# An adaLN feed-forward with MX-rounded operands: Silu and gate product over two PSUM banks at once

## The chip, the cores and the metric

One core of one Trainium2 chip. The metric is the device time of one execution in microseconds (us), lower is better; each kernel is given by the median of several runs. The engines go by the profile's short names: PE (TensorE matmuls), PEld (its weight loads), DVE (VectorE), ACT (ScalarE), POOL (GpSimd) and SP (SyncE), whose queue issues the DMAs.

## What is computed

The input x is 128 batches of 32 x 512, in float32. A small network on cond (three 128-wide layers, two GELUs, a softmax over 8 experts) gives each batch its own 32 x 32 mixing matrix and a bias. Then comes a gated feed-forward in which both operands of every product are rounded in groups of 32 along the contracted axis:

```python
def mx_qdq(x):                      # groups of 32
    amax = max(abs(group))
    scale = exp2(floor(log2(amax)) - 7)
    q = round_to_4bit_exponent_3bit_mantissa(group / scale)
    return q * scale

c = einsum('boi,bih->boh', agg_w, x) + agg_b[:, :, None]
g = mx_qdq(c) @ mx_qdq(w_gate).T    # 4096 rows, 512 -> 1376
u = mx_qdq(c) @ mx_qdq(w_up).T
out = x + mx_qdq(silu(g) * u) @ mx_qdq(w_down).T   # 1376 -> 512
```

## The kernel before

**Tiles.** The 4096 rows are 32 tiles of 128 rows (4 batches each). The units of rounding (`UNITS`, L25) are, in this order, the row blocks of gate and up weights (w0 to w3), one unit x0 with the mixed input of tiles 0 to 3, w4, w5, then the four row blocks of the down weights (d0 to d3) mixed with tiles 0 and 1, and then tiles 2 to 31 alone. `p` is a unit's number: tile t is unit t + 11 from t = 2, d3 is unit 12, tile 2 is unit 13. A tile's unit holds its hidden values (1376 columns) and, through tile 27 (`has_x`, L35), also the mixed input of the tile four further on (512 columns), so 1888 columns in all.

**Rounding a unit.** DVE takes the group maxima (`maxima`, L483), ACT makes three sets of exponents of them (`scales`, L343, L346, L350), POOL (for some units POOL and DVE) scales up (`scaled_up`, L205), DVE clips and casts to fp8 (`round8`, L498), ACT casts back to bf16 (`convert`, L358), DVE scales down (`scale_down`, L508), and SP issues a DMA transpose (`turn`: wT L250, wdT L253, QT L261), from whose result PE multiplies.

**A tile on PE** (L647 to L655). `gate_up(j, s)` for the slices s = 0, 1, 2 of 512, 512 and 352 columns: each has 4 matmuls into its bank of G and 4 into its bank of U (L626). Then `mix(j + 4)`, the mixing product of the tile four ahead, into bank CP (L602, through tile 27), then `down(j - 3)`, 11 matmuls into bank Y (L639). PSUM's 8 banks are G0 to G2, U0 to U2, Y and CP. `gate_up(j, s)` waits until the gate product of tile j - 1, slice s, is done (`mul_r`). `down(j)` waits for the transpose of tile j and until DVE has added tile j - 1's result (`add_x`, L521), for Y is one bank. `down(0)` also waits for the transpose of d3.

**The order on ACT and DVE is written out by hand**, and each engine does its instructions in that order, so a wait holds up all that stands behind it. In the round of tile t (unit p) it is:

- ACT: silu(t, 0), convert(p - 2), silu(t, 1), silu(t, 2), `evict_mixed(t + 4)` (L385), scales(p). Where the unit before was no tile (tiles 0, 1 and 2), no convert stands between the first two Silus.
- DVE: add_x(t - 4), gate(t, 0), scale_down(p - 2), gate(t, 1), gate(t, 2), maxima(p), scale_up(p - 1) where DVE has a part in it, round8(p - 1). Add_x begins with tile 4.
- POOL: the first 512 columns of a unit after the round8 of the unit before; the other 1376 after the scale_down of the unit before.
- SP: the store of tile t - 4, an input load every fourth tile, turn(p - 2).

At the end DVE runs scale_up(42), round8(42), scale_down(41), add_x(28), scale_down(42), and then the last three add_x as PE gives them.

`silu(t, s)` (L390) waits for slice s on PE (`gu_r`), reads G[s] and writes its columns of S; `gate(t, s)` (L515) waits for it (`silu_r`) and multiplies by U[s].

Of the kernel before, what the change touches and what calls it, by code (L numbers as in the profile page):

```python
# [4 lines left out]
P = 128  # L5
GROUP = 32
B, C, D = 128, 32, 512
# [10 lines left out]
XH = D + F  # L18
SLICES = [512, 512, 352]
OFF = [0, 512, 1024]  # L20
QMAX = 240.0
AHEAD = 4
FIRST = 4
# [61 lines left out]
def adaln_mx_ffn(nc, x, cond, W0, b0, W1, b1, W2, b2, cw, cb, wg, wu, wd, out):  # L85
    f32, bf16, f8 = mybir.dt.float32, mybir.dt.bfloat16, mybir.dt.float8e4
    i32, i16 = mybir.dt.int32, mybir.dt.int16
    ALU, ACT, AX = mybir.AluOpType, mybir.ActivationFunctionType, mybir.AxisListType
# [4 lines left out]
    with ExitStack() as ctx:  # L93
# [3 lines left out]
        def pb(name, shape, dt):  # L97
            return ctx.enter_context(nc.psum_tensor(name, shape, dt))
# [15 lines left out]
        S = sb("S", [P, 3, WIDE], f32)  # L114
# [36 lines left out]
        bd = sb("bd", [P, TILES, P], f32)  # L151
        abias = sb("abias", [P, TILES], f32)

        G = [pb(f"G{n}", [P, 512], f32) for n in range(3)]
        U = [pb(f"U{n}", [P, 512], f32) for n in range(3)]
        Y = pb("Y", [P, 512], f32)
        CP = pb("CP", [P, 512], f32)
        MIXED = (CP, G[0], G[1], G[2])
# [35 lines left out]
        def upper(ap):  # L194
            return ap.bitcast(i16).rearrange("p (n two) -> p n two", two=2)[:, :, 1]

        def hidden(t, s):
            return S[:, t % 3, D + OFF[s]:D + OFF[s] + SLICES[s]]

        def x_tile(t):  # L200
            return X[:, t % XRING, :]
# [130 lines left out]
        @block.scalar  # L332
        def _(act):
            act.dma_start(condn[:, :], cond).then_inc(cond_in, 16)
            act.dma_start(w0s[:, :], W0).then_inc(mlp_in[0], 16)
            act.dma_start(b0c[:, :], b0.rearrange("(p a) -> p a", a=1)).then_inc(mlp_in[0], 16)
            act.dma_start(w1s[:, :], W1).then_inc(mlp_in[1], 16)
            act.dma_start(b1c[:, :], b1.rearrange("(p a) -> p a", a=1)).then_inc(mlp_in[1], 16)

            def scales(p):  # L340
                g = width(p) // GROUP
                act.wait_ge(max_r, p + 1)
                act.activation(ex[:, p % 2, 0:g], upper(am[:, p % 2, 0:g]), ACT.Relu, bias=ex_bias[:, 0:1],  # L343
                               scale=1.0 / 128).then_inc(ex_r, 1)
                act.wait_ge(ex_r, p + 1)
                act.activation(inv[:, p % 2, 0:g].bitcast(i32), ex[:, p % 2, 0:g], ACT.Identity,  # L346
                               bias=inv_bias[:, 0:1], scale=-float(1 << 23)).then_inc(inv_r, 1)
                if p >= 3:
                    act.wait_ge(down_r, p - 2)
                act.activation(sc[:, p % 3, 0:g, :].bitcast(i16), ex[:, p % 2, 0:g].unsqueeze(2).broadcast_to([P, g, 2]),  # L350
                               ACT.Identity, bias=sc_bias[:, 0:1], scale=128.0).then_inc(sc_r, 1)

            def convert(p):
                w = width(p)
                act.wait_ge(round_r, p + 1)
                if p >= 2:
                    act.wait_ge(down_r, p - 1)
                act.activation(q16[:, p % 2, 0:w], q8[:, p % 2, 0:w], ACT.Copy).then_inc(conv_r, 1)  # L358

            def gelu(n):  # L360
                act.wait_ge(mlp_pe, n + 2)
                act.activation((h0T, h1T)[n][:, :], Y[:, 0:P], ACT.Gelu, bias=(b0c, b1c)[n][:, 0:1]).then_inc(mlp_act, 1)

            def exponentials():
                act.wait_ge(logit_r, 3)
                act.activation(eatt[:, :], logit[:, :], ACT.Exp, accum_out=esum[:, 0:1]).then_inc(exp_r, 1)

            def diagonals():
                act.wait_ge(bd_zero, 2)
                act.wait_ge(mlp_pe, 6)  # L370
                for bl in range(BT):
                    rows = slice(C * bl, C * bl + C)
                    to = bd[rows, :, rows].rearrange("p t (q o) -> p o q t", q=OQ)
                    for n in range(2):
                        act.activation(to[:, 4 * n:4 * n + 4, :, :],
                                       U[n][rows, :].rearrange("p (o q t) -> p o q t", q=OQ, t=TILES),
                                       ACT.Copy).then_inc(bd_r, 1)
                act.activation(abias[:, :], Y[:, 0:TILES], ACT.Copy).then_inc(bd_r, 1)  # L378

            def evict_mixed(i):  # L380
                to = S[:, 2, i * D:(i + 1) * D] if i < FIRST else S[:, (i - AHEAD) % 3, 0:D]
                if i == 0:
                    act.wait_ge(bd_r, 2 * BT + 1)
                act.wait_ge(mix_r, i + 1)
                act.activation(to, (MIXED[i] if i < FIRST else CP)[:, :], ACT.Identity,  # L385
                               bias=abias[:, i:i + 1]).then_inc(c_r, 1)

            def silu(t, s):
                act.wait_ge(gu_r, 3 * t + s + 1)
                act.activation(hidden(t, s), G[s][:, 0:SLICES[s]], ACT.Silu).then_inc(silu_r, 1)  # L390

            act.wait_ge(pick_r, 3)
            scales(0)
            gelu(0)
            gelu(1)
            scales(1)
            convert(0)
            exponentials()
            scales(2)
            convert(1)  # L400
            diagonals()
            scales(3)
            convert(2)
            for i in range(FIRST):
                evict_mixed(i)
            scales(4)
            convert(3)
            for p in range(5, LASTP + 1):
                if is_tile(p):
                    t = UNITS[p][1]  # L410
                    silu(t, 0)
                    if is_tile(p - 1):
                        convert(p - 2)
                    silu(t, 1)
                    silu(t, 2)
                    if has_x(p):
                        evict_mixed(t + AHEAD)
                    scales(p)
                else:
                    if is_tile(p - 1):  # L420
                        convert(p - 2)
                    scales(p)
                    convert(p - 1)
            convert(LASTP - 1)
            convert(LASTP)
# [3 lines left out]
        def _(dve):  # L429
# [39 lines left out]
            def maxima(p):  # L469
                kind, n = UNITS[p]  # L470
                if kind == "w":
                    dve.wait_ge(w_in[n % 3], weight_loads(n))
                elif kind == "d":
                    dve.wait_ge(d_in[n], 16)
                elif kind == "x":
                    dve.wait_ge(c_r, FIRST)
                else:
                    if has_x(p):
                        dve.wait_ge(c_r, n + AHEAD + 1)
                    dve.wait_ge(mul_r, 3 * (n + 1))  # L480
                if p >= 2:
                    dve.wait_ge(ex_r, p - 1)
                dve.tensor_reduce(am[:, p % 2, 0:width(p) // GROUP], groups(values(p)), AX.X, ALU.max,  # L483
                                  apply_absolute_value=True).then_inc(max_r, 1)
# [25 lines left out]
                                  sc[:, p % 3, 0:g, :].unsqueeze(2).broadcast_to([P, g, 16, 2]),  # L510
                                  ALU.mult).then_inc(down_r, 1)

            def gate(t, s):
                dve.wait_ge(silu_r, 3 * t + s + 1)
                dve.tensor_tensor(hidden(t, s), hidden(t, s), U[s][:, 0:SLICES[s]], ALU.mult).then_inc(mul_r, 1)  # L515

            def add_x(t):
                dve.wait_ge(y_r, t + 1)
# [20 lines left out]
            for p in range(4, LASTP + 1):  # L539
                if is_tile(p):  # L540
                    t = UNITS[p][1]
                    if t >= AHEAD:
                        add_x(t - AHEAD)
                    gate(t, 0)
                    scale_down(p - 2)
                    gate(t, 1)
                    gate(t, 2)
                    maxima(p)
                    scale_up(p - 1)
                    round8(p - 1)  # L550
                else:
                    maxima(p)
                    scale_up(p - 1)
                    round8(p - 1)
                    scale_down(p - 2)
# [10 lines left out]
        def _(pe):  # L566
# [27 lines left out]
            def mix(i):  # L594
                if i == 0:
                    pe.wait_ge(bd_r, 2 * BT + 1)
                if i % 4 == 0:
                    c = i // 4
                    pe.wait_ge(x_in[c % 4], 16 * (c // 4 + 1))
                if i > FIRST:  # L600
                    pe.wait_ge(c_r, i)
                pe.matmul((MIXED[i] if i < FIRST else CP)[:, :], bd[:, i, :], x_tile(i),  # L602
                          start=True, stop=True).then_inc(mix_r, 1)

            def turned(p):
# [1 line left out]

            def gate_up(j, s):
                if j:
                    pe.wait_ge(mul_r, 3 * (j - 1) + s + 1)  # L610
                if s == 0 and j == 0:
                    turned(AT["x", 0])
                    turned(AT["w", 1])
# [70 lines left out]
```

## Time and profile before

| | us |
|---|---|
| median of 3 runs (363.66 to 367.46) | 364.89 |
| the profiled execution's own time | 366.56 |
| its span, from first to last instruction | 364.8 |
| PE busy | 278.6 (76%) |
| DVE busy | 271.9 (75%) |
| ACT busy | 195.4 (54%) |
| POOL busy | 127.0 (35%) |

The mean granted clock of TensorE is 0.905 of full speed. Busy time counts an engine's instructions and not its waits. The span starts at 0; the profiled execution took 1.76 us more than its span. In the rows below a shape such as 128x1888 is partitions x elements; the time in brackets is the engine's idle time ahead of an instruction, and what ended it. The durations of matmuls are modelled, their start times are not.

### The profile page before, as it was taken

To read this page: it belongs to the slowest core of one execution; us is meant where nothing else is said; L and a number is where in the kernel's file an instruction comes from. 1 tells how busy PE (TensorE), PEld (TensorE's weight loads), DVE (VectorE), ACT (ScalarE), POOL (GpSimd) and SP (SyncE) were. 2 spreads that over 40 slices of the span, in tenths; PEclk is the share of its full clock that TensorE was granted. 3 is DMA by queue.
4 is the path that set the end of the run, shared out by engine and by line. 5 is a ranking of instruction groups with operands and counts; after the bars stand their busy time and mean duration, and the time that the engine had idled before them with its cause. 6 is when DMAs were issued, how large, how long until landed. Compare 5 with 4: busy or idle time off the path is not lost.

```text
span 364.8 us, 3640 instructions
## 1 busy us (share of the span) xinstructions
PE 278.6 (76%) x1212; PEld 130.6 (36%) x1212; DVE 271.9 (75%) x287; ACT 195.4 (54%) x317; POOL 127.0 (35%) x78
## 2 busy tenths in 40 slices
PE   1104500349449699999999999999999999999675
PEld 1104200114113244444444444444544444444221
DVE  2891099926888477888887888888788888789831
ACT  3624945534465166665666665566665566654510
POOL 6220222311131333354444345444345435334200
PEclk9999675558687899999999999999999999999958
DMA  7779219990314234555494357537434543435251
GB/s 228 216 255 226 86 31 252 294 252 2 75 37 75 45 77 113 123 165 109 108 193 118 84 140 165 112 86 206 103 85 95 112 97 84 111 84 122 68 137 60
DMA packets 94499, 45.87 MB, mean 126 GB/s; under 512 B 82640, under 2 KB 83024, under 8 KB 94480
## 3 DMA queue, kind: packets, MB, share of 16 engines
q1 hardware_dynamic: 93760, 45.44, 50.9%
q10 hardware_dynamic: 720, 0.20, 0.2%
q8 instruction: 10, 0.16, 0.2%
q14 instruction: 9, 0.07, 0.1%
HBM read 17.18 MB, written 8.39 MB: 70 GB/s over the span
## 4 chain that ended last, share of the span: by engine, by line
PE 62%; DVE 3%; issue 1%; DMA 1%; ACT 1%; POOLq 1%; DVEq 0%
PE Y L639 22%; PE G L626 17%; PE U L626 17%; PE CP L602 6%; DMA wdT<-d 1%; DVE yo L521 1%; ACT q L358 1%; DVE q L498 1%; POOLq L93 1%; DVE d L508 0%; DVE S L205 0%; DVE dnat L205 0%; DVE S L515 0%; DVE am L483 0%; DVEq L506 0%
## 5 line engine op out<-in xcount | busy, mean ns | idle before, releaser
L205 POOL TENSOR_TENSOR S<-S,inv 128x1376 f32<-128x1376 f32 (+3 forms) x58 | 105.5, 1818 | 165.5 <-DVE d L508 92.7
L626 PE MATMUL G<-wT,QT 128*128 128x512 bf16 x336 | 118.7, 357 | 0.0
L626 PE MATMUL U<-wT,QT 128*128 128x512 bf16 x336 | 118.2, 357 | 0.0
L639 PE MATMUL Y<-wdT,QT 128*128 128x512 bf16 (+1 forms) x352 | 86.8, 398 | 10.6 <-DVE yo L521 6.8
L483 DVE TENSOR_REDUCE am<-S 128x59 f32<-128x1888 f32 (+2 forms) x33 | 68.0, 2060 | 20.5 <-ACT S L385 17.9
L358 ACT ACTIVATE q<-q 128x1888 bf16<-128x1888 fp8e4 (+3 forms) x43 | 72.8, 1692 | 14.5 <-DVE q L498 14.5
L515 DVE TENSOR_TENSOR S<-S,U 128x512 f32<-128x512 f32 (+1 forms) x96 | 57.8, 627 | 17.5 <-ACT S L390 14.1
L508 DVE TENSOR_TENSOR d<-q,sc 128x1888 bf16<-128x1888 bf16 (+3 forms) x43 | 46.9, 1091 | 28.9 <-ACT q L358 27.1
L390 ACT ACTIVATE S<-G 128x512 f32<-128x512 f32 (+1 forms) x96 | 52.2, 549 | 21.8 <-PE U L626 19.1
L343 ACT ACTIVATE ex<-am,ex_bias 128x59 int16<-128x59 int16 (+3 forms) x43 | 14.8, 343 | 86.1 <-DVE am L483 85.8
L639 PEld LDWEIGHTS Y<-wdT,QT 128*128 128x128 bf16 (+1 forms) x352 | 35.4, 101 | 65.2 <-issue 29.2
L626 PE MATMUL G<-wT,XT 128*128 128x512 bf16 (+1 forms) x48 | 22.7, 475 | 39.9 <-DMA XT<-d 23.7
L626 PEld LDWEIGHTS U<-wT,QT 128*128 128x128 bf16 x336 | 32.8, 98 | 34.2
L626 PEld LDWEIGHTS G<-wT,QT 128*128 128x128 bf16 x336 | 32.8, 98 | 34.1
L602 PE MATMUL CP<-X,bd 128*128 128x512 f32 x58 | 31.0, 617 | 8.0 <-ACT abias L378 8.0
L498 DVE TENSOR_SCALAR q<-S 128x1888 fp8e4<-128x1888 f32 (+2 forms) x33 | 36.5, 1106 | 0.2
L521 DVE TENSOR_TENSOR yo<-X,Y 128x512 f32<-128x512 f32 x32 | 21.8, 680 | 14.7 <-PE Y L639 14.7
L385 ACT ACTIVATE S<-CP,abias 128x512 f32<-128x512 f32 x29 | 19.9, 687 | 10.3 <-PE CP L602 10.2
L626 PEld LDWEIGHTS G<-wT,XT 128*128 128x128 bf16 x48 | 5.8, 121 | 51.9 <-DMA XT<-d 24.5
L205 POOL TENSOR_TENSOR wnat<-wnat,inv 128x1024 f32<-128x1024 f32 (+1 forms) x6 | 10.9, 1824 | 37.5 <-ACT inv L346 24.5
L626 PE MATMUL U<-wT,XT 128*128 128x512 bf16 (+1 forms) x48 | 22.5, 473 | 0.0
L350 ACT ACTIVATE sc<-ex,sc_bias 128x118 int16<-128x118 int16 (+3 forms) x43 | 16.0, 372 | 0.0
(61 smaller groups left out, 128.4 us busy)
## 6 DMA issues: line engine op xcount, KB each, us to landing
X<-in_x_dram SPq DMA_DIRECT2D x8, 1024.0 KB, 5.7
out_dram<-yo SPq DMA_DIRECT2D x32, 256.0 KB, 2.0
dnat<-in_L_ffn_w_down_dram SPq DMA_DIRECT2D x4, 688.0 KB, 5.3
wnat<-in_L_ffn_w_gate_dram SPq DMA_DIRECT2D x4, 512.0 KB, 6.5
wnat<-in_L_ffn_w_up_dram SPq DMA_DIRECT2D x4, 512.0 KB, 7.3
wnat<-in_L_ffn_w_gate_dram SPq DMA_DIRECT2D x2, 256.0 KB, 3.0
wnat<-in_L_ffn_w_up_dram SPq DMA_DIRECT2D x2, 256.0 KB, 4.0
QT<-d SPq DMA_TRANSPOSE x32, 4.1
```

What stands on the lines that cost most here:

```text
L205: return eng.tensor_tensor(v, v, inv[:, p % 2, first:last].unsqueeze(2).broadcast_to([P, last - first, GROUP]), ALU.mult)
L358: act.activation(q16[:, p % 2, 0:w], q8[:, p % 2, 0:w], ACT.Copy).then_inc(conv_r, 1)
L385: act.activation(to, (MIXED[i] if i < FIRST else CP)[:, :], ACT.Identity, bias=abias[:, i:i + 1]).then_inc(c_r, 1)
L390: act.activation(hidden(t, s), G[s][:, 0:SLICES[s]], ACT.Silu).then_inc(silu_r, 1)
L483: dve.tensor_reduce(am[:, p % 2, 0:width(p) // GROUP], groups(values(p)), AX.X, ALU.max, apply_absolute_value=True).then_inc(max_r, 1)
L498: dve.tensor_scalar(q8[:, p % 2, 0:width(p)], values(p), QMAX, -QMAX, ALU.min, ALU.max, saturate=False).then_inc(round_r, 1)
L508: dve.tensor_tensor(d16[:, p % 2, 0:width(p)].rearrange(split, j=16, k=2), q16[:, p % 2, 0:width(p)].rearrange(split, j=16, k=2), sc[:, p ...
L515: dve.tensor_tensor(hidden(t, s), hidden(t, s), U[s][:, 0:SLICES[s]], ALU.mult).then_inc(mul_r, 1)
L521: dve.tensor_tensor(yo[:, t % 2, :], x_tile(t), Y[:, :], ALU.add).then_inc(sum_r, 1)
L602: pe.matmul((MIXED[i] if i < FIRST else CP)[:, :], bd[:, i, :], x_tile(i), start=True, stop=True).then_inc(mix_r, 1)
L626: last = pe.matmul(bank[:, 0:w], xk, wT[:, m * DC + k, OFF[s]:OFF[s] + w], start=(k == 0), stop=(k == DC - 1))
L639: last = pe.matmul(Y[:, :], QT[0:n, j % 3, DC + c, :], wdT[0:n, c, :], start=(c == 0), stop=(c == FC - 1))
```

## The change

The first two slices of G get one tensor of two PSUM banks (GA), the third keeps a bank (GB), and likewise U (UA, UB). PE still writes one bank at a time, in the same order. Silu and gate product become two instructions a tile in place of three: the first over the 1024 columns of slices 0 and 1, the second over the 352 of slice 2. The first Silu waits for slice 1 (`gu_r` at 3t + 2), the second for slice 2. PE's slices 0 and 1 both wait for the first gate product of the tile before, slice 2 for the second. In the written order silu(t, 1) and gate(t, 1) now stand for slice 2 and stay where they were; silu(t, 2) and gate(t, 2) are gone.

```diff
+HALVES = [1024, 352]
...
-        G = [pb(f"G{n}", [P, 512], f32) for n in range(3)]
-        U = [pb(f"U{n}", [P, 512], f32) for n in range(3)]
+        GA, UA = pb("GA", [P, 1024], f32), pb("UA", [P, 1024], f32)
+        GB, UB = pb("GB", [P, 512], f32), pb("UB", [P, 512], f32)
+        G = [GA[:, 0:512], GA[:, 512:1024], GB[:, :]]
+        U = [UA[:, 0:512], UA[:, 512:1024], UB[:, :]]
+        GH, UH = (GA, GB), (UA, UB)
...
-        def hidden(t, s):
-            return S[:, t % 3, D + OFF[s]:D + OFF[s] + SLICES[s]]
+        def hidden(t, half):
+            return S[:, t % 3, D + 1024 * half:D + 1024 * half + HALVES[half]]
...
-            def silu(t, s):
-                act.wait_ge(gu_r, 3 * t + s + 1)
-                act.activation(hidden(t, s), G[s][:, 0:SLICES[s]], ACT.Silu).then_inc(silu_r, 1)
+            def silu(t, half):
+                act.wait_ge(gu_r, 3 * t + half + 2)
+                act.activation(hidden(t, half), GH[half][:, 0:HALVES[half]], ACT.Silu).then_inc(silu_r, 1)
...
                     silu(t, 1)
-                    silu(t, 2)
...
-                    dve.wait_ge(mul_r, 3 * (n + 1))
+                    dve.wait_ge(mul_r, 2 * (n + 1))
...
-            def gate(t, s):
-                dve.wait_ge(silu_r, 3 * t + s + 1)
-                dve.tensor_tensor(hidden(t, s), hidden(t, s), U[s][:, 0:SLICES[s]], ALU.mult).then_inc(mul_r, 1)
+            def gate(t, half):
+                dve.wait_ge(silu_r, 2 * t + half + 1)
+                dve.tensor_tensor(hidden(t, half), hidden(t, half), UH[half][:, 0:HALVES[half]],
+                                  ALU.mult).then_inc(mul_r, 1)
...
                     gate(t, 1)
-                    gate(t, 2)
...
-                    pe.wait_ge(mul_r, 3 * (j - 1) + s + 1)
+                    pe.wait_ge(mul_r, 2 * (j - 1) + s // 2 + 1)
```

The eviction and the mixing product name their bank's columns (`[:, 0:512]`) and do the same as before.

## Rows read from the trace of the kernel before

**Rows 1.** A stretch: length, busy (instructions) of PE, PEld, DVE, ACT, POOL; PEclk, DMA, GB/s

```profile
121.70:338.00 216.30, 216.30 (x1014) 102.91 (x1015) 177.84 (x191) 129.36 (x216) 93.88 (x52) 0.99 0.49 114
```

**Rows 2.** Groups by line and shape: busy us, mean ns of one, idle before

```profile
L515 DVE TENSOR_TENSOR S<-S,U 128x512 f32<-128x512 f32 x64 | 43.7, 683 | 13.3 <-ACT S L390 10.0
L390 ACT ACTIVATE S<-G 128x512 f32<-128x512 f32 x64 | 37.7, 592 | 11.8 <-PE U L626 9.1
...
L515 DVE TENSOR_TENSOR S<-S,U 128x352 f32<-128x352 f32 x32 | 16.4, 514 | 4.2 <-ACT S L390 4.2
L390 ACT ACTIVATE S<-G 128x352 f32<-128x352 f32 x32 | 14.8, 463 | 10.0 <-PE U L626 10.0
...
L205 DVE TENSOR_TENSOR wnat<-wnat,inv 128x1024 f32<-128x1024 f32 x5 | 6.6, 1315 | 0.0
```

**Rows 3.** Timeline of one tile in the middle: start us, us, engine, line, op

```profile
204.56 0.38 PE L626 MATMUL G<-wT,QT 128*128 128x512 bf16 x1
...
206.98 1.77 ACT L358 ACTIVATE q<-q 128x1888 bf16<-128x1888 fp8e4 x1
...
207.80 0.38 PE L626 MATMUL U<-wT,QT 128*128 128x512 bf16 x1
...
208.84 1.14 DVE L508 TENSOR_TENSOR d<-q,sc 128x1888 bf16<-128x1888 bf16 x1 [1.03 <-ACT q L358]
...
209.89 1.11 DVE L515 TENSOR_TENSOR S<-S,U 128x512 f32<-128x512 f32 x2
...
210.12 2.51 POOL L205 TENSOR_TENSOR S<-S,inv 128x1376 f32<-128x1376 f32 x1 [2.55 <-DVE d L508]
...
211.10 2.12 DVE L483 TENSOR_REDUCE am<-S 128x59 f32<-128x1888 f32 x1
...
212.44 0.38 PE L626 MATMUL G<-wT,QT 128*128 128x512 bf16 x1
...
213.13 1.13 DVE L498 TENSOR_SCALAR q<-S 128x1888 fp8e4<-128x1888 f32 x1
213.25 0.35 ACT L343 ACTIVATE ex<-am,ex_bias 128x59 int16<-128x59 int16 x1 [2.30 <-DVE am L483]
...
213.88 0.38 ACT L350 ACTIVATE sc<-ex,sc_bias 128x118 int16<-128x118 int16 x1
...
214.18 0.68 DVE L521 TENSOR_TENSOR yo<-X,Y 128x512 f32<-128x512 f32 x1
```

**Rows 4.** The transposes into QT, from their issue on SyncE's queue

```profile
DMA to landing us min/median/max: 3.5/4.1/6.1
```

**Rows 5.** Timeline of the start-up, tiles 2 and 3, engine by engine

```profile
108.35 1.42 ACT L390 ACTIVATE S<-G 128x512 f32<-128x512 f32 x3
...
109.70 0.61 PE L626 MATMUL G<-wT,XT 128*128 128x512 bf16 x1 [5.16 <-DVE S L515]
...
115.49 0.38 PE L626 MATMUL U<-wT,XT 128*128 128x512 bf16 x1
...
117.12 0.88 DVE L508 TENSOR_TENSOR d<-q,sc 128x1376 bf16<-128x1376 bf16 x1 [0.88 <-issue]
...
121.66 4.22 PE L639 MATMUL Y<-wdT,QT 128*128 128x512 bf16 x11 [3.74 <-DMA wdT<-d]
```

**Rows 6.** Timeline of the end, tiles 30 and 31, engine by engine

```profile
332.21 0.38 PE L626 MATMUL U<-wT,QT 128*128 128x512 bf16 x1
...
338.42 1.34 ACT L358 ACTIVATE q<-q 128x1376 bf16<-128x1376 fp8e4 x1
...
339.24 0.38 PE L626 MATMUL U<-wT,QT 128*128 128x512 bf16 x1
...
339.85 0.88 DVE L508 TENSOR_TENSOR d<-q,sc 128x1376 bf16<-128x1376 bf16 x1 [0.61 <-ACT q L358]
...
340.87 2.51 POOL L205 TENSOR_TENSOR S<-S,inv 128x1376 f32<-128x1376 f32 x1 [4.52 <-DVE d L508]
...
348.28 4.85 PE L639 MATMUL Y<-wdT,QT 128*128 128x512 bf16 x11 [5.09 <-DVE yo L521]
```

More of the change, by code:

```diff
@@ L384, in evict_mixed @@
                 act.wait_ge(mix_r, i + 1)
-                act.activation(to, (MIXED[i] if i < FIRST else CP)[:, :], ACT.Identity,
+                act.activation(to, (MIXED[i] if i < FIRST else CP)[:, 0:512], ACT.Identity,
                                bias=abias[:, i:i + 1]).then_inc(c_r, 1)
-            def silu(t, s):
-                act.wait_ge(gu_r, 3 * t + s + 1)
-                act.activation(hidden(t, s), G[s][:, 0:SLICES[s]], ACT.Silu).then_inc(silu_r, 1)
+            def silu(t, half):
+                act.wait_ge(gu_r, 3 * t + half + 2)
+                act.activation(hidden(t, half), GH[half][:, 0:HALVES[half]], ACT.Silu).then_inc(silu_r, 1)
             act.wait_ge(pick_r, 3)
@@ L601, in mix @@
                     pe.wait_ge(c_r, i)
-                pe.matmul((MIXED[i] if i < FIRST else CP)[:, :], bd[:, i, :], x_tile(i),
+                pe.matmul((MIXED[i] if i < FIRST else CP)[:, 0:512], bd[:, i, :], x_tile(i),
                           start=True, stop=True).then_inc(mix_r, 1)
```

## The prediction

> **What bounds the kernel now.** I read the table of stretches first, for it shows where PE is the pace. From 121.70 to 338.00 us PE is busy 216.30 of 216.30 us at clock 0.99 [rows 1]: tiles 4 to 31 start without a gap. Then I read one such tile on the timeline. PE starts the next tile 7.88 us later (204.56 to 212.44), and ACT, DVE and POOL only have to keep up [rows 3]. The two ends are different. PE stands idle 3.74 us before its first down product at 121.66, waiting for the transpose of d3 [rows 5], and 5.09 us before down(29) at 348.28, which waits for DVE [rows 6]. So the change costs what it costs at these two ends, and in the middle only what is over the slack.
>
> **The new instructions.** No row has a Silu of 1024 columns. From 592 ns for 512 and 463 for 352 [rows 2] a column costs 0.81 ns, so 1024 take 0.592 + 0.413 = 1.00 us. The gate product, by 683 and 514 ns, takes 0.683 + 0.541 = 1.22 us. Three Silus in a row take 1.42 us [rows 5] against a sum of 1.65, so neighbours overlap by 0.11, and what follows the big Silu starts 0.90 after it. The DVE pair takes 1.11 against 1.20 [rows 3]: overlap 0.08, step 1.14. The bounds: a Silu over two banks costs no less than one of 512 (0.59) and, as nearest row above, two of 512 (1.18); the gate product no less than 0.68 and, by the SBUF product of 1024 columns beside a busy POOL, 1.32 [rows 2]. I take the values by slope, as the two shapes of the same instruction are nearest. What is saved on an engine is small: two Silus occupy 1.07, the new one 1.00; two gates 1.28, the new one 1.22.
>
> **The middle: hidden.** Let s be the start of the first Silu. It now waits for slice 1: 207.80 + 0.38 + 0.04 = 208.22 [rows 3]. The convert behind it starts at s + 0.90 and, at 1.77, ends at s + 2.67. Scale_down follows 0.09 later (206.98 + 1.77 to 208.84), at s + 2.76, and takes 1.14. The small gate starts 1.05 after it (208.84 to 209.89), s + 3.81, and ends s + 4.32. Maxima begin 0.10 later, s + 4.42, and end s + 6.54. The exponents start 0.03 later, the last of them 0.63 after the first (213.25 to 213.88) with 0.38, so ACT is free at s + 7.48 to 7.58 [rows 3]. The next Silu is due at s + 7.88: 0.30 to 0.40 us of slack, thin. With the upper bound of the Silu, 0.18 more, it still holds. The other covers:
> - PE's next tile starts at 212.44 = s + 4.22, and the big gate is done at s + 1.03 + 1.22 = s + 2.25. If that cover were gone, PE would wait for every microsecond over.
> - POOL starts 0.14 after scale_down's end (209.98 to 210.12), s + 4.04, and ends s + 6.55. Round8 starts there in place of 213.13, add_x 1.05 later and ends at s + 8.31 [rows 3]; the next big gate is due at s + 8.91.
> - The transpose is issued at s + 3.92, lands 4.1 us later and reaches PE 0.1 later [rows 4], s + 8.12. The down product that needs it starts 11 matmuls of 0.216 before the next tile, that is 1.84 after the next s: s + 9.72. With the longest landing of 6.1 it is 0.4 late; that goes with an input load, of which four fall into the middle: 0 to 1.6 us, and I take 0, for most land in 4.1.
>
> So 24 tiles of the middle cost nothing. In the last tiles, without the mixing product, the tile is 7.03 us (332.21 to 339.24) [rows 6], the down product is due at s + 7.03 + 1.84 - 0.85 = s + 8.02 (0.85 is what the tile is shorter by), and the transpose at s + 8.12: 0.1 us, once.
>
> **The start-up: +2.4 us.** At tiles 1 and 2 all slices are ready while ACT is still converting, and three Silus run behind it (108.35, 1.42 us [rows 5]; the same a round earlier). The first gate ends later by 0.41 (Silu) and 0.54 (gate): 0.95. Behind scale_down the pair of 1.11 is one of 0.51, so the maxima and the whole round shift by 0.95 - 0.60 = 0.35. Tile 2 starts its round 0.35 late, and PE, which waits for its first gate, begins tile 3 at 109.70 + 0.35 + 0.95 = 111.00. Slice 1 of tile 3 was done at 115.49 + 0.38, so now 117.17. Here the order on ACT bites: silu(3, 0) waits for slice 1, and convert(12), the last weight unit d3, is queued behind it. Before, the Silu needed slice 0 only and was out of the way. Now it starts at 117.21, the convert at 118.11, with 1.34 it ends at 119.45, and scale_down starts at 119.54 in place of 117.12 [rows 5]. That is +2.42, and behind scale_down stand the transpose of d3 and down(0): 121.66 becomes 124.08. From there the middle is a shifted copy.
>
> **The end: +2.1 us.** Slice 1 of tile 31 is done at 339.24 + 0.38; the first Silu starts at 339.66, the convert at 340.56 in place of 338.42, with 1.34 it ends at 341.90, and scale_down starts at 341.99 in place of 339.85 [rows 6]: +2.14. Maxima now run from 343.41 to 345.00, and POOL, released by scale_down (339.85 + 0.88 to 340.87), ends at 343.01 + 2.51 = 345.52 and is still last ahead of round8. All up to add_x(28) and down(29) hangs on that, so 348.28 becomes 350.42, and the last three down products follow as they are.
>
> **Sum.** 2.42 + 0.1 + 2.14 = 4.65 us on the profiled execution: 366.56 + 4.65 = 371.2. That execution is 1.67 above the median of the runs; on the median it is 364.89 + 4.65 = 369.5 us, 1.3% more.
>
> **Two rules weighed.** PE's full row [rows 1] may hide room: its 512-column matmuls stand 0.216 us apart. The Trainium skill (Perfetto Trace Analysis, Identifying the Most-Contended Engine) warns that a matmul's busy share is no measure of headroom, and that the share of weight loads is better; here that is 102.91 of 216.30, or 48%. By the busy share PE is at its peak, by this rule it may not be. The start times decide for me: from 204.56 to 207.80 there are 15 distances, each 0.216 [rows 3], the same beside quite different work of ACT and DVE. The second rule speaks for the change: the Trainium skill (VectorE: DVE Perf Modes, The TRN2 errata) says that VectorE and ScalarE pay a fixed cost per instruction and that large tiles pay it once. The trace agrees on the fixed part (592 ns for 512 columns, of which 413 go by columns). By it the kernel would gain, which is rival C.
>
> **Rivals.**
> - **A, the clock comes back sooner.** PE's first 12 matmuls of tile 3 run at the lower of the clock's two levels, 1.2 GHz in place of 2.4, with twice the distance, 0.43 us (the 5.79 us from the first start to the sixteenth [rows 5] are 12 x 0.43 + 3 x 0.216). At the high level slice 1 would be done 2.5 us sooner, the Silu would be no later than the round8 that the convert needs anyway, and the start-up would cost 0.35 only: 364.89 + 0.35 + 0.1 + 2.14 = 367.5. For it: where the level rises is not fixed by the kernel. Against it: PE is idle ahead of tile 3 as before, 1.3 us longer even.
> - **B, the slack in the middle is not there.** If a two-bank Silu, or the work beside it, costs more than 0.35 us over my sum, each of 24 tiles pays the rest. At 0.6 more: 24 x 0.25 = 6 us, 375.5. For it: 0.30 is thin. Against it: the upper row of the Silu takes only 0.18.
> - **C, faster: ACT and DVE are the real pace.** If PE's full row were only matmuls stretched between waits, what counts is their occupancy, and each tile saves 0.07 on ACT and 0.06 on DVE: 32 x 0.13 = 4.2 us, 360.7. It decides if PE's matmuls in the middle move closer together than 0.216 us. Against it: the even distance, and DVE is idle 1.03 ahead of scale_down.
> - **D, the transposes are late behind input loads.** 4 x 0.4 on top of the forecast: 371.1. Against it: the load, too, is issued later by what add_x is.
>
> **How the numbers follow.** The forecast gets 0.62, A 0.19, B 0.06, C 0.04, D 0.09. About 1% (3.6 us) is what a measurement of this kernel can tell from no change. The forecast is 1.0 us above that line; moving the rise of the clock at either end by a microsecond moves it by half of one, so part of it, 0.07, falls within 1%. Slower: 0.55 + 0.06 + 0.09 = 0.70; within 1%: 0.19 + 0.07 = 0.26; faster: 0.04. The range goes from below A, with the 1 us that these clock steps give, 366.5, over D with the Silu's and gate's upper bounds at three places (0.28 each, some 1.5 with the clock), 373.0. B and C stay outside.
>
> **What would show it.** Right: 96 Silus become 64, of 1.00 and 0.46 us; PE without a gap from about 124 us for 216 us; the idle time ahead of down(0) near 5 us and ahead of down(29) near 7.2; in the middle the first Silu starts 0.04 after slice 1, with ACT idle 0.3 to 0.4 ahead of it; scale_down 3.9 us behind the Silu's start at its end. Wrong: waits of PE for DVE or DMA in the middle (B, D), tile 3 at the high level throughout (A), a tile below 7.88 us (C).

## The result and the profile after

The kernel after took 371.38 us in the median (370.01 to 374.19, 4 runs), the kernel before beside it 365.41 (363.66 to 367.46, 4 runs): ratio 1.0171, 95% interval 1.0089 to 1.0253. It is slower, by about 6 us. The forecast was 4.65 us more, 369.5 us and 1.3%, and 371.38 lies within the stated range. The profiled execution took 370.88 us, 4.3 us more than that of before; its span is 368.9. Here and below a median is of all executions of a kernel, and a ratio leaves out the slow ones, over 1.5% above the fastest of the same kernel.

A profile is one execution, and executions of one kernel here lie 4 to 8 us apart (the kernel before, in 29 runs on one chip: 361.72 to 369.73). So I compare stretches between marks inside a profile, and never the ends of two spans.

First the groups by line and shape of the kernel after (busy us, mean ns of one, idle before), which answer to [rows 2]:

```profile
L518 DVE TENSOR_TENSOR S<-S,UA 128x1024 f32<-128x1024 f32 x32 | 39.1, 1221 | 31.3 <-ACT S L394 31.3
...
L394 ACT ACTIVATE S<-GA 128x1024 f32<-128x1024 f32 x32 | 32.7, 1023 | 21.9 <-PE UA L629 21.0 <-remote 0.9
...
L518 DVE TENSOR_TENSOR S<-S,UB 128x352 f32<-128x352 f32 x32 | 16.4, 513 | 2.2 <-ACT S L394 2.2
...
L394 ACT ACTIVATE S<-GB 128x352 f32<-128x352 f32 x32 | 14.6, 456 | 3.7 <-PE UB L629 3.7
```

The two-bank Silu takes 1023 ns and the gate product 1221, against 1.00 and 1.22 us forecast. Two Silus of 512 columns held ACT 1.07 us.

The timeline of one tile in the middle, which answers to [rows 3]:

```profile
203.97 1.02 ACT L394 ACTIVATE S<-GA 128x1024 f32<-128x1024 f32 x1 [0.28 <-PE UA L629]
...
204.89 1.77 ACT L362 ACTIVATE q<-q 128x1888 bf16<-128x1888 fp8e4 x1
...
206.75 1.14 DVE L511 TENSOR_TENSOR d<-q,sc 128x1888 bf16<-128x1888 bf16 x1 [0.50 <-ACT q L362]
...
207.81 0.51 DVE L518 TENSOR_TENSOR S<-S,UB 128x352 f32<-128x352 f32 x1
...
208.03 2.51 POOL L209 TENSOR_TENSOR S<-S,inv 128x1376 f32<-128x1376 f32 x1 [3.01 <-DVE d L511]
...
208.20 0.38 PE L629 MATMUL GA<-wT,QT 128*128 128x512 bf16 x1
...
208.41 2.12 DVE L486 TENSOR_REDUCE am<-S 128x59 f32<-128x1888 f32 x1
...
210.57 1.15 DVE L501 TENSOR_SCALAR q<-S 128x1888 fp8e4<-128x1888 f32 x1
...
211.19 0.38 ACT L354 ACTIVATE sc<-ex,sc_bias 128x118 int16<-128x118 int16 x1
...
211.63 0.68 DVE L525 TENSOR_TENSOR yo<-X,Y 128x512 f32<-128x512 f32 x1
...
211.85 1.02 ACT L394 ACTIVATE S<-GA 128x1024 f32<-128x1024 f32 x1 [0.28 <-PE UA L629]
```

The next tile starts 7.88 us after the one before, as it did. The order of the forecast is there: convert 0.92 behind the Silu's start, scale_down at + 2.78 (forecast 2.76), small gate at + 3.84 (3.81), maxima at + 4.44 (4.42), and the last exponents free ACT just in time. ACT is idle 0.28 us ahead of the next Silu (0.30 to 0.40 forecast). POOL ends at 210.54, and round8 starts at 210.57, just behind it. The maxima end at 210.53, and in the kernel before round8 started 0.09 us ahead of their end [rows 3], so POOL holds it up by some 0.1 us.

The start-up, tiles 2 and 3, answers to [rows 5]:

```profile
109.70 1.01 ACT L394 ACTIVATE S<-GA 128x1024 f32<-128x1024 f32 x1
...
112.02 0.61 PE L629 MATMUL GA<-wT,XT 128*128 128x512 bf16 x1 [5.97 <-DVE S L518]
...
117.60 1.02 ACT L394 ACTIVATE S<-GA 128x1024 f32<-128x1024 f32 x1 [0.91 <-PE UA L629]
...
118.52 1.34 ACT L362 ACTIVATE q<-q 128x1376 bf16<-128x1376 fp8e4 x1
...
119.95 0.87 DVE L511 TENSOR_TENSOR d<-q,sc 128x1376 bf16<-128x1376 bf16 x1
...
124.49 4.00 PE L642 MATMUL Y<-wdT,QT 128*128 128x512 bf16 x9 [4.88 <-DMA wdT<-d]
```

Silu(3, 0) waits for slice 1 and starts at 117.60; the convert behind it starts 0.92 later; scale_down(12) starts at 119.95, and PE waits 4.88 us ahead of down(0) in place of 3.74.

The end answers to [rows 6]:

```profile
326.28 2.51 POOL L209 TENSOR_TENSOR S<-S,inv 128x1376 f32<-128x1376 f32 x1 [3.00 <-DVE d L511]
...
328.82 1.14 DVE L501 TENSOR_SCALAR q<-S 128x1888 fp8e4<-128x1888 f32 x1 [0.63 <-POOL S L209]
...
329.88 0.68 DVE L525 TENSOR_TENSOR yo<-X,Y 128x512 f32<-128x512 f32 x1
...
330.70 2.54 PE L642 MATMUL Y<-wdT,QT 128*128 128x512 bf16 x11 [0.31 <-DVE yo L525]
...
343.76 1.02 ACT L394 ACTIVATE S<-GA 128x1024 f32<-128x1024 f32 x1 [0.76 <-PE UA L629]
...
344.68 1.34 ACT L362 ACTIVATE q<-q 128x1376 bf16<-128x1376 fp8e4 x1
...
346.11 0.87 DVE L511 TENSOR_TENSOR d<-q,sc 128x1376 bf16<-128x1376 bf16 x1
...
354.48 1.87 PE L642 MATMUL Y<-wdT,QT 128*128 128x512 bf16 x4 [7.19 <-DVE yo L525]
```

The last four rows are the forecast's: Silu, convert, scale_down(40) 2.35 us after the Silu's start, and 7.19 us of idle PE ahead of down(29) in place of 5.09. The first four are not. In the round of tile 28 round8 waits 0.63 us for POOL, so add_x(25) comes late, and PE, in tile 29, waits for it ahead of down(26).

The table has the marks of all runs, in us, each a difference of two start times on the timeline. "To scale_down" goes from PE's first matmul of tile 1 to scale_down(12); "tiles" from PE's first matmul of tile 4 to that of tile 31; "to down" from there to down(29); "last" from down(29) to the end of the last addition.

| kernel | to scale_down | tiles | to down | last |
|---|---|---|---|---|
| before | 32.46 | 210.28 | 12.28 | 13.97 |
| after | 34.30 | 210.98 | 14.38 | 11.93 |
| e1, the whole change again | 34.96 | 211.27 | 14.39 | 12.08 |
| e2, start-up alone | 35.21 | 210.93 | 12.28 | 11.73 |
| e3, middle alone | 32.51 | 210.62 | 12.83 | 14.16 |
| e4, end alone | 32.47 | 210.74 | 14.39 | 11.47 |
| e5, two-bank tensors alone | 32.52 | 210.67 | 12.28 | 11.60 |
| e6, the late wait alone | 32.62 | 210.77 | 13.96 | 12.39 |
| e7, whole change, new order | 31.94 | 210.28 | 12.78 | 12.38 |
| e8, three instructions, new order | 32.02 | 210.28 | 12.95 | 12.39 |
| e9, whole change, filler on ACT | 34.69 | 215.37 | 14.39 | 11.59 |
| e10, whole change, matmuls in the gaps | 34.20 | 210.75 | 14.38 | 10.08 |
| e11, before, matmuls in the gaps | 32.52 | 210.68 | 12.29 | 10.89 |
| e12, whole change, both | 31.94 | 210.28 | 12.78 | 10.08 |

The third column hardly moves for a kernel. "Last" does: 11.60 and 13.97 for two kernels that differ in nothing there. "Tiles" holds up to 0.7 us of matmuls at the low clock level in tile 4 (e2). "To scale_down" is 32.46 to 32.52 wherever tiles 0 to 3 are as before. With two instructions there and the old order it goes by how many matmuls of tile 3 run at the low level: 8, 9, 11, 12 and 13 of them in e10, after, e9, e1 and e2, and 34.20, 34.30, 34.69, 34.96 and 35.21 us.

Two stretches stand in no column. From scale_down(12) to PE's first matmul of tile 4, which takes in down(0), it is 8.61 us in the kernel before and 9.18 in the kernel after. These 0.57 us are no wait but down(0) itself, 4.06 us from its start to tile 4 before and 4.64 after, and the two-bank tensors alone (e5), with all waits of the kernel before, have 4.65 too. And from PE's first matmul of tile 0 to that of tile 1, where PE also waits for the transposed weights, the profiles have 12.6 to 15.7 us, whatever the kernel.

### The profile page after: what moved, and what is told of

It is laid out like the page before. It is cut to its first block, busy times and chain, and to the rows that moved or that the text cites. A ratio compares the mean times of both kernels' runs of the same rounds, so it can differ in the third digit from the quotient of the medians.

```text
span 368.9 us, 3553 instructions
## 1 busy us (share of the span) xinstructions
PE 275.2 (75%) x1189; PEld 130.1 (35%) x1212; DVE 272.2 (74%) x255; ACT 187.9 (51%) x285; POOL 127.0 (34%) x78
## 4 chain that ended last, share of the span: by engine, by line
PE 61%; DVE 5%; issue 2%; ACT 2%; POOL 1%; DMA 1%; POOLq 1%; DVEq 0%
PE Y L642 20%; PE UA L629 13%; PE GA L629 13%; PE CP L605 6%; PE GB L629 4%; PE UB L629 4%; ACT q L362 1%; DVE S L518 1%; POOL S L209 1%; DMA wdT<-d 1%; DVE yo L525 1%; DVE q L501 1%; DVE S L209 1%; ACT S L394 1%; DVE d L511 1%
## 5 line engine op out<-in xcount | busy, mean ns | idle before, releaser
L629 PE MATMUL UA<-wT,QT 128*128 128x512 bf16 x220 | 83.3, 379 | 0.4
L629 PE MATMUL GA<-wT,QT 128*128 128x512 bf16 x217 | 82.4, 380 | 0.1
L518 DVE TENSOR_TENSOR S<-S,UA 128x1024 f32<-128x1024 f32 x32 | 39.1, 1221 | 31.3 <-ACT S L394 31.3
L629 PE MATMUL GA<-wT,XT 128*128 128x512 bf16 x32 | 16.5, 516 | 40.0 <-DMA XT<-d 23.8
L394 ACT ACTIVATE S<-GA 128x1024 f32<-128x1024 f32 x32 | 32.7, 1023 | 21.9 <-PE UA L629 21.0
L629 PE MATMUL GB<-wT,QT 128*128 128x352 bf16 x112 | 33.8, 312 | 0.2
L629 PE MATMUL UB<-wT,QT 128*128 128x352 bf16 x112 | 33.8, 313 | 0.0
L629 PEld LDWEIGHTS GA<-wT,QT 128*128 128x128 bf16 x224 | 21.9, 98 | 26.9 <-issue 0.5
L629 PEld LDWEIGHTS UA<-wT,QT 128*128 128x128 bf16 x224 | 21.9, 98 | 26.7 <-issue 0.3
L629 PEld LDWEIGHTS GA<-wT,XT 128*128 128x128 bf16 x32 | 4.0, 124 | 49.3 <-DMA XT<-d 24.7
```

The costliest lines, as they stand in the source:

```text
L394: act.activation(hidden(t, half), GH[half][:, 0:HALVES[half]], ACT.Silu).then_inc(silu_r, 1)
L518: dve.tensor_tensor(hidden(t, half), hidden(t, half), UH[half][:, 0:HALVES[half]], ALU.mult).then_inc(mul_r, 1)
L629: last = pe.matmul(bank[:, 0:w], xk, wT[:, m * DC + k, OFF[s]:OFF[s] + w], start=(k == 0), stop=(k == DC - 1))
```

## The experiments

The first four ran on one chip: the whole change once more, and its parts. The next four ran on a second chip and the last four on a third, each beside the kernel before (medians 366.17, 366.48 and 366.12 us), so runs of different groups are best compared by their ratios. T1 to T6 are the theories named in the expectations. For the parts, the number of instructions was made a choice of each tile:

```diff
+def merged(t):
+    return t < 4             # e2; 4 <= t < 28 in e3; t >= 28 in e4; True in e1
+def parts(t):
+    return [(0, 2), (2, 3)] if merged(t) else [(0, 1), (1, 2), (2, 3)]
```

**The whole change again.** 

> The whole change once more, beside its parts on one chip. Theory T1 (the price is paid at the two ends, where the first Silu waits for slice 1 and a convert stands behind it): +4.2 to +6.0 us, ratio 1.012 to 1.017, and equal to the sum of the start-up alone, the middle alone and the end alone. Rival T2 (each of the 32 tiles pays a little): the same total, but spread 4/24/4 over the three parts.

372.16 us (370.42 to 373.31), ratio 1.0176 (1.0130 to 1.0223), +6.4 us. The size of the loss holds.

**The start-up alone.** 

> Two instructions a tile only in tiles 0 to 3, three in all others. T1: +2.4 us as forecast, or +1.8 us as the trace after suggests (scale_down(12) 1.8 us late once the drift ahead of it is taken off), so ratio 1.005 to 1.007; idle time ahead of down(0) near 4.9 us in place of 3.7. T2: 4/32 of 6 us, +0.75 us, ratio 1.002.

368.21 us, ratio 1.0047 (1.0010 to 1.0083), +1.7 us. Scale_down(12) comes 2.7 us later than in the kernel before. "Tiles" is 0.65 longer, all of it in tile 4 at the low level, and down(29) comes as before. T2's 0.75 us is inside the interval too, but not in the marks.

**The middle alone.** 

> Two instructions a tile only in tiles 4 to 27. T1: no change (within 0.5 us), no gap on PE, ACT idle 0.28 us ahead of each first Silu. T2: 24/32 of 6 us, +4.5 us. T3 (the saved fixed costs of ACT and DVE set the pace): 3 us faster.

369.19 us, ratio 1.0071 (1.0035 to 1.0108), +2.6 us where T1 said none. From tile 5 to tile 28 the profile has 7.88 us a tile and no gap, so T2 has no place there, and T3 falls. But the change in the middle leaves a debt. DVE in this run, tiles 27 to 30 (the profile is of the longest of the 12 executions, 370.89 us):

```profile
316.50 1.14 DVE L533 TENSOR_TENSOR d<-q,sc 128x1888 bf16<-128x1888 bf16 x1 [0.50 <-ACT q L383]
...
321.39 0.68 DVE L546 TENSOR_TENSOR yo<-X,Y 128x512 f32<-128x512 f32 x1
...
321.98 0.68 DVE L540 TENSOR_TENSOR S<-S,UA 128x512 f32<-128x512 f32 x1
...
323.56 1.14 DVE L533 TENSOR_TENSOR d<-q,sc 128x1888 bf16<-128x1888 bf16 x1 [0.89 <-issue]
...
330.57 1.14 DVE L533 TENSOR_TENSOR d<-q,sc 128x1888 bf16<-128x1888 bf16 x1 [0.85 <-issue]
```

The three-instruction tiles from 28 on take over a DVE that is late by what the two-instruction round left: add_x ends at 322.07, the gate product follows at once, and scale_down comes 7.06 and 7.01 us after the one before, while PE needs 7.03. Counted from PE's start of the tile, scale_down is 1.3 us later than in the run of two-bank tensors alone (e5, below) at tiles 28, 29 and 30. Only the shorter units of the end let DVE catch up: at tile 31 it is 0.6 late, and down(29) comes 0.55 us later (12.83 against 12.28). That is 0.55 of the 2.6 us. No other fixed mark moves; "last" is 14.16, which 13.97 of the kernel before shows too. So some 2 us of this run are not placed; the interval's low end, 1.3 us in all, leaves 0.7. The expectation of T1, no change within 0.5 us, missed.

**The end alone.** 

> Two instructions a tile only in tiles 28 to 31. T1: +2.1 us by the late scale_down(40), and 0.3 to 0.5 us more by PE waiting for add_x(25), together +2.4 to +2.6 us, ratio 1.007; scale_down(40) starts 2.1 us later behind slice 1 of tile 31. How much of it reaches the end depends on where the clock rises in the last three down products. T2: +0.75 us.

368.60 us, ratio 1.0081 (1.0044 to 1.0118), +3.0 us. Down(29) comes 2.11 us later behind tile 31, and tile 29 takes 7.50 us in place of 7.03, by the same wait of 0.31 us for add_x(25) as in the kernel after. T1 holds. The three parts add to 7.3 us against 6.4 for the whole, inside their intervals.

**Two-bank tensors with three instructions.** The merging is off (`merged` returns False), the tensors stay GA, GB, UA, UB. 

> GA, GB, UA, UB as in the change, but three Silus and three gate products a tile with the waits of before. T1: no change, ratio within 0.3% of 1, since only the tensors' names and grouping differ. If instead the layout of PSUM costs by itself, this run shows it: up to +2 us, as the middle alone (+0.7%) had no gap in its middle tiles. It also says how far a ratio of nothing lies from 1.

366.61 us, ratio 1.0009 (0.9977 to 1.0041). The layout costs nothing that shows, and a change of nothing lies within some 0.4% of 1 here.

**The late wait alone.**

```diff
-                act.wait_ge(gu_r, 3 * t + parts(t)[i][1])
+                act.wait_ge(gu_r, 3 * t + max(parts(t)[i][1], 2))
```

> Three Silus and three gate products, but the first Silu waits for slice 1 as in the change. T1 (it is the late wait with the convert behind it): about +1.7 us at the end (scale_down(40) 1.7 us later behind slice 1, for the Silu ahead of the convert is 0.4 shorter) and +0.7 us at scale_down(12), together +2.4 to +2.7 us, some half of the whole change. Rival T4 (it is the length of the two-bank instructions): no change.

368.28 us, ratio 1.0047 (1.0015 to 1.0079), +1.7 us. ACT and DVE at tile 31:

```profile
341.28 0.60 ACT L415 ACTIVATE S<-GA 128x512 f32<-128x512 f32 x1 [0.59 <-PE UA L651]
...
341.78 1.34 ACT L383 ACTIVATE q<-q 128x1376 bf16<-128x1376 fp8e4 x1
...
343.21 0.88 DVE L533 TENSOR_TENSOR d<-q,sc 128x1376 bf16<-128x1376 bf16 x1 [0.60 <-ACT q L383]
```

Scale_down(40) comes 1.93 us after the Silu's start in place of 2.35, for the Silu is 0.4 shorter, and down(29) is 1.68 us late (13.96 against 12.28), as forecast. At the start-up it is 0.1 and not 0.7: the clock rose after 9 matmuls of tile 3 and not after 12, slice 1 was done that much sooner, and the Silu waited for it only 0.32 us, where the convert of the kernel without the late wait stood 0.22 us for round8 anyway. The wait alone is worth about 1.8 of the 5 us by the marks. The rest comes only with the two-bank instructions, which stand ahead of the convert and stretch the rounds of tiles 1 and 2: from PE's first matmul of tile 1 to that of tile 3 it is 26.38 us in the kernel after and 25.05 before, 1.33 more (1.30 forecast). So T4 has its part too.

**The whole change in a new order.** Both lines move in the round of a tile, on ACT and on DVE:

```diff
-                    silu(t, 0)
                     if is_tile(p - 1):
                         convert(p - 2)
+                    silu(t, 0)
                     silu(t, 1)
...
-                    gate(t, 0)
                     scale_down(p - 2)
+                    gate(t, 0)
                     gate(t, 1)
```

> The whole change, with convert(p - 2) ahead of the first Silu on ACT and scale_down(p - 2) ahead of the first gate product on DVE. T1: the price goes: scale_down(12) 1.0 us earlier than before the change, counted from tile 0, the end 0.5 us later (maxima of tile 31 wait for the big gate product), no wait of PE for add_x(25); in all -0.5 us against before, and 4 to 5 us less than the whole change. T4 (the length of the two-bank instructions costs, in whatever order): stays 4 us above before.

365.16 us (364.02 to 368.86), ratio 0.9981 (0.9950 to 1.0011). The loss is gone. That is some 7 us below the whole change in its old order, by the ratios (0.9981 against 1.0176) and by the medians, where 4 to 5 were forecast; the two intervals leave 5 to 9. Four rows: scale_down(12), then convert(40), scale_down(40) and the maxima of tile 31:

```profile
117.52 0.88 DVE L532 TENSOR_TENSOR d<-q,sc 128x1376 bf16<-128x1376 bf16 x1 [1.47 <-ACT q L383]
...
337.94 1.34 ACT L383 ACTIVATE q<-q 128x1376 bf16<-128x1376 fp8e4 x1
...
339.36 0.88 DVE L532 TENSOR_TENSOR d<-q,sc 128x1376 bf16<-128x1376 bf16 x1 [0.94 <-issue]
...
342.49 1.59 DVE L507 TENSOR_REDUCE am<-S 128x43 f32<-128x1376 f32 x1
```

Scale_down(12) comes 31.94 us after tile 1's first matmul, against 32.52 in the run of two-bank tensors alone: 0.58 sooner. From tile 0, as in the forecast of 1.0, it is 46.55 against 47.50, or 0.95 sooner, but 0.37 of that lies ahead of tile 1, in the stretch that scatters by 3 us. Convert(40) no longer waits for slice 1. Down(29) is 0.50 us late behind tile 31, as forecast, since the maxima of tile 31 stand behind the big gate product. PE has no gap from tile 4 to tile 31.

**Three instructions in the new order.** 

> Three Silus and three gate products with the waits of before, and the same new order. T1: scale_down(12) 0.8 us earlier counted from tile 0, the end as before: -0.8 us. If this and the run with two instructions a tile come out alike within 0.5 us, the merging itself is worth nothing either way once nothing is queued behind it.

366.77 us, ratio 0.9981 (0.9943 to 1.0018). By ratio the same as with two instructions; by medians 1.6 us apart, with wider scatter (363.81 to 370.82). Down(29) is 0.67 us late where none was forecast. Merging in itself is worth nothing that can be measured, which here means less than some 2 us.

**A filler on ACT.**

```diff
                     scales(p)
+                    if 4 <= t < 28:
+                        act.activation(junk[:, :], pad[:, :], ACT.Copy)
```

> The whole change, with one more ACT copy of 576 columns (about 0.65 us, 0.55 from start to start) at the end of ACT's round in tiles 4 to 27. T1 (the slack of the loop first Silu, convert, scale_down, small gate, maxima, exponents is the 0.28 us of idle time ahead of the first Silu): each of the 24 tiles gets 0.27 us longer, 8.15 in place of 7.88, in all +6.5 us over the whole change, some +12 us over before. Rival T5 (ACT is busy for only half of the time, so it has room): no change against the whole change.

375.65 us, ratio 1.0283 (1.0246 to 1.0320): 3.5 us over the whole change by the medians, 3.9 by the ratios, where 6.5 were forecast. T5 falls: an engine idle for half of its time had no room for 0.57 us a tile. But the size was off. ACT at two tiles, and PE's first wait:

```profile
173.24 0.67 ACT L450 ACTIVATE junk<-pad 128x576 f32<-128x576 f32 x1
...
173.81 1.00 ACT L419 ACTIVATE S<-GA 128x1024 f32<-128x1024 f32 x1
...
181.30 0.67 ACT L450 ACTIVATE junk<-pad 128x576 f32<-128x576 f32 x1
...
181.87 1.00 ACT L419 ACTIVATE S<-GA 128x1024 f32<-128x1024 f32 x1
...
198.86 2.55 PE L671 MATMUL Y<-wdT,QT 128*128 128x512 bf16 x11 [0.28 <-DMA QT<-d]
```

ACT's round is 8.06 us and not 8.15: the Silu that follows straight behind overlaps the copy by 0.10. So each tile is 0.18 over PE's 7.88. PE kept 7.88 for some nine tiles nevertheless and first waited at 198.86, for the transpose: 9 x 0.18 is the 1.6 us of slack that the forecast had for the transpose. The mark "tiles" grows by 4.4 us. Up to tile 28 it is 2.7, which is 24 x 0.18 less the 1.6. Nearly all the rest comes in tiles 28 and 29, where PE alone would need 7.03 and 7.49 us (with its wait for add_x(25)) but takes 8.06 and 8.05: it waits 0.87 and 0.86 us for DVE's additions. A slack that hides a late engine in long tiles is owed back in short ones.

**Matmuls in the two gaps.** Their results are read by nobody:

```diff
+                if j == 3:
+                    pe.wait_ge(mul_r, part_count(2))
+                    for i in range(16):
+                        pe.matmul(Y[:, :], wT[:, 0, 0:P], wT[:, 1, 0:512], start=True, stop=True)
                 if j >= 3:
                     down(j - 3)
...
+            pe.wait_ge(mul_r, part_count(TILES - 1))
+            for i in range(24):
+                pe.matmul(GA[:, 0:512], wdT[:, 0, 0:P], wdT[:, 1, :], start=True, stop=True)
             for j in range(TILES - 3, TILES):
                 down(j)
```

> The whole change, with matmuls whose results nobody reads in PE's two idle times: 16 ahead of down(0) and 24 ahead of down(29). T6 (the clock's level at the ends is worth as much as the change's waits, and makes the runs scatter): down(0) takes 2.4 us in place of 4.0 to 4.7, the last three down products with their additions 10.2 us in place of 11.5 to 14.2; 3 to 5 us less than the whole change, and a smaller scatter of the runs. If the clock does not matter there: no change.

367.21 us (363.70 to 368.85), ratio 1.0019 (0.9983 to 1.0054): 5 us below the whole change by the medians, 5.7 by the ratios. The stretches of down(29) and down(30) in the kernel after (length, busy of PE, PEld, DVE, ACT, POOL, then PEclk):

```profile
354.40:358.90 4.50, 4.18 (x10) 1.45 (x11) 0.87 (x1) 0.00 (x0) 0.00 (x0) 0.57 0.95 203
...
359.70:362.30 2.60, 2.54 (x11) 1.00 (x11) 0.00 (x0) 0.00 (x0) 0.00 (x0) 1.00 0.27 101
```

and those of down(0), down(29) and down(30) here:

```profile
121.80:124.20 2.40, 2.39 (x12) 1.10 (x13) 0.18 (x1) 0.03 (x1) 1.05 (x1) 1.00 0.00 0
...
349.30:351.80 2.50, 2.48 (x11) 0.99 (x11) 0.84 (x1) 0.00 (x0) 0.00 (x0) 1.00 0.89 191
...
352.70:355.20 2.50, 2.42 (x10) 1.00 (x11) 0.00 (x0) 0.00 (x0) 0.00 (x0) 1.00 0.90 220
```

Down(0) takes 2.4 us and "last" is 10.08 us (10.2 forecast), all at the high level of the clock, where the kernel after had 0.57 in down(29). The profiled execution is the fastest of the 12, 363.70 us, so the median hides more than these rows show. The scatter did not shrink, so it comes from elsewhere as well. One place is tile 0: 12.98 us to tile 1 here at a granted clock of 0.66, and 12.62 in the run of three instructions in the new order, also profiled in its fastest execution, against 15.54 in the kernel before at 0.51. What decides between them stays open.

**The same in the kernel before**, with 13 and 18 matmuls. 

> Three Silus and three gate products as before, with 13 such matmuls ahead of down(0) and 18 ahead of down(29). T6: down(0) 2.4 us in place of 4.1, the last three down products 10.2 us; 3 to 5 us faster than before. Against the whole change with such matmuls it shows the change's price without the clock at the ends: 4.5 to 5 us.

362.13 us (361.56 to 364.89), ratio 0.9910 (0.9879 to 0.9940). The whole change with such matmuls lies 5.1 us above it (4.0 by the ratios), as forecast: that is the price of the change with most of the clock's part at the ends taken out. Not all of it is out, as the profile, of the slowest of the nine executions, shows: PE still stood idle 2.14 us ahead of down(0), which took 3.65 us from its start to tile 4 and not the 2.4 forecast. "Last" is 10.89 and not 10.2, since one new wait appeared:

```profile
353.89 2.55 PE L664 MATMUL Y<-wdT,QT 128*128 128x512 bf16 x11 [1.67 <-DMA QT<-d]
```

Down(30) waits for its transpose, which the slower down(29) used to hide.

**New order and matmuls in the gaps.** 

> The whole change with convert(p - 2) ahead of the first Silu and scale_down(p - 2) ahead of the first gate product, and 12 and 20 such matmuls in the two idle times. T1 and T6 together: 1.3 us from the order and 3 to 5 us from the clock, so 360.5 to 362.5 us, ratio 0.984 to 0.989: faster than both kernels.

363.07 us (360.39 to 364.21), ratio 0.9904 (0.9868 to 0.9941). It beats the kernel before by 3.5 us by the ratio (2.2 to 4.8), and the kernel after by more, though its 363.07 lies 0.6 above what I expected, and it is no better than the kernel before with such matmuls.

## Why the prediction was right, and where not

**The middle hides it: held in the profiles.** Tiles 4 to 27 run at 7.88 us with two instructions or three; the loop of first Silu, convert, scale_down, small gate, maxima and exponents has 0.28 us to spare, and the filler showed that slack to be real. The run with two instructions in the middle alone was 2.6 us slower all the same: 0.55 of it is handed on to tiles 28 to 31 and not paid in the middle, the rest has no place. D, late transposes behind input loads, did not happen: no wait of PE for QT in the kernel after.

**The start-up, +2.42: held, with the clock's part in it.** Scale_down(12) comes 1.8, 2.5, 2.7, 2.2 and 1.7 us later than in the kernel before (after, e1, e2, e9, e10). In the kernel after the low level lasted for 9 matmuls of tile 3 and not for 12, and the loss is the smaller; this is a piece of rival A. Where it lasted for 12 again, in e1, the loss is 2.5. The cause is shown: with the convert ahead of the Silu it goes (e7).

**The end, +2.14: held.** 2.10 to 2.11 us in every run with two instructions at the end, 1.68 with the wait alone, 0.50 in the new order.

**The step that failed** is "In the last tiles ... the transpose at s + 8.12: 0.1 us, once". What comes late there is not the transpose but add_x(25), and it makes tile 29 0.46 to 0.47 us longer (0.31 of it shows as idle time of PE, whose matmul durations are modelled). The numbers stood in the forecast: POOL ends at s + 6.55, round8 waits for it, add_x ends at s + 8.31. I held that against the next big gate product only, due at s + 8.91, and not against the down product, due at s + 8.02 in the short tiles. The one bank Y makes each addition a condition of the next down product.

**The sum.** 2.4 + 0.47 + 2.11 make 5.0 us. The two comparisons with the kernel before say 6.0 and 6.4, the lower with an interval down to 3.3, the other down to 4.8; the pair with matmuls in the gaps says 4.0 to 5.1. So the mechanisms carry 5 us, and what is above it, if anything, is not placed. The middle alone has the same open rest.

**Luck.** The forecast of 4.65 us was made for the profiled execution, and that grew by 4.3. But two of its assumptions did not hold there. Behind down(0) the middle was to be a shifted copy, and down(0) and tile 4 took 0.6 and 0.2 us more at the low level. The last three down products were to follow as they are, and took 2.04 us less, 11.93 in place of 13.97. Another 1.0 us of the difference lies ahead of tile 1. So the costs at the two ends were forecast rightly, and that the two totals lie so near is chance.

**Rivals.** C, that ACT and DVE set the pace: the middle alone was not faster, and the merged Silu saved its 0.05 us a tile for nothing. B, no slack in the middle: it was there. A, the clock: it did not take the loss away, but it moves more than I gave it, 2.4 us in the last three down products alone (13.97 in the kernel before, 11.60 with the two-bank tensors alone).

**Grouping.** One instruction of 1024 columns is cheaper than two of 512, 1023 ns against 2 x 592, but it saves time on engines that had it to spare. The fixed cost per instruction is the one that the Trainium skill says a large tile pays once (VectorE: DVE Perf Modes, The TRN2 errata); it says so of sources in SBUF, and the Silu here reads PSUM. The Trainium skill also says that grouping can improve throughput "if the engine is saturated", and that where the engines are not saturated but cause gaps on others, breaking up instructions may let work be completed sooner (Perfetto Trace Analysis, Optimizing Scalar/DVE Operations). The runs agree for the old order, where grouping lost 5 us; in the new order two instructions and three come out alike.

## What to carry to other kernels

Where an order is written out by hand, a merged instruction inherits the latest of its parts' waits, and all that stands behind it in the queue inherits it too. Ask first what is queued behind it, and move that ahead. Merging itself won nothing here, where PE is the pace in the middle; what it wins where ACT or DVE is the pace, no run here shows. Compare every late instruction with every one that waits for it, also with those that are due sooner in the shorter tiles of the end.

## What I had not expected of the hardware

- The last three down products took 11.5 to 14.2 us for the same work, by where the granted clock rose: 0.50 and 0.61 in down(29) and down(30) of the kernel before (348.20 to 353.20 and 354.00 to 358.20), 0.57 and 1.00 in the kernel after. Matmuls of no use in the gap ahead made it 10.08 to 10.89.
- PE can run for some nine tiles at its own pace while ACT's loop is 0.18 us a tile too long, before the first wait shows. A kernel with only a few such tiles would, by this, have shown no wait of PE in the middle.
